# One exponential and a leaky step replaced by two exponentials and a maximum, with the written-out order of all five engines laid anew, in a graph kernel on one Trainium2 core

## The chip, the cores and the metric

The kernel runs on one NeuronCore of a Trainium2 chip. The metric is device time in microseconds (us) of one execution. Before the change it is 893.15 us, the median of three runs (892.59 to 893.81).

## The reference

32 graphs, each with node features x (256 x 256) and an adjacency matrix adj (256 x 256), pass through four layers. After each one, x becomes layernorm(x + layer(x)).

- Layer 0: two hypergraph convolutions on the 0/1 pattern H of adj, with a relu and a layer norm over 512 columns between them.
- Layer 1: three GCN layers, adj @ (x @ W) + b, with a relu after the first two.
- Layer 2: mean aggregate: relu([x, adj @ x / deg] @ W^T).
- Layer 3: attention, which is where the arithmetic changes:

```python
y = x @ w
s = y @ a
A = s[..., :, None] + s[..., None, :]
A = jnp.tanh(A / 8.0) * 8.0
A = jnp.where(A >= 0, A, 0.1 * A)          # the leaky step
A = jnp.exp(A) * A_shape
A = A / jnp.sum(A, axis=-1, keepdims=True)
A = A * jnp.sum(A_shape, axis=-1, keepdims=True)
out = A @ x @ w
```

All is in float32.

## The kernel before, in words

Each graph is a chain of small steps, and four graphs ("lanes" 0 to 3) are in flight at a time; 32 graphs make eight rounds of four. Every lane has its own SBUF buffers and two PSUM banks (`ps`, both halves also called `bank[q][0]` and `bank[q][1]`). A float32 product is made of three passes over operands split in a high and a low part: TensorE's helper (L366, L545 and L554 for three operand forms) multiplies high by high, high by low and low by high. ScalarE (ACT) makes the high part by a copy into the rounded type, VectorE (DVE) or GpSimd (POOL) makes the low part by subtraction. Where only the low part of one operand is late, a product is cut in two steps: "ya" does the passes that need high parts alone, "y" the last pass.

The order of the work is written out by hand for each engine. `STEPS_PE`, `STEPS_SC`, `STEPS_DV`, `STEPS_GP` give the steps of one graph on TensorE, ScalarE, VectorE and GpSimd, and `TURNS_..` is a string of digits: each digit plays the next step of that lane ("w" a step of the weights' set-up, from `ONCE_..`). `TURNS_SP` names the DMAs in order (a, x: loads of adj and x; t, b: a transposed block copy out to DRAM and home; o: the store). Each engine plays its list strictly in order, and each step waits for the steps it names (`after(step, q, it)`). From the second round to the seventh the strings repeat: one graph enters, one leaves, and every engine plays one pattern per graph, with the lanes rotated. This stretch is called a slot below.

The steps the prediction speaks of, by name, engine and line:

- X2 (PE L366), X2f (ACT L697, relu with bias, two instructions), X2h (ACT L649, high part), X2l (POOL L1071).
- S3a, S3 (PE), S3h (ACT L717), S3l (DVE L955), o3a, o3 (PE): the third GCN layer. o3 waits for S3l.
- V (DVE L934), Vh (ACT L649), Vl (POOL L1071), ya, y (PE L366): the last product of layer 0. ya waits for Vh, y waits for Vl.
- K (PE), Kh (ACT L681), dmax, drec, Dn (DVE, L850 to L858), Kl (DVE L863): of the next graph.
- sv (DVE L995), aggr3 (DVE L905), rs3 (POOL L1148), s8 (POOL L1155), x3 (ACT L625): scores and norm of layer 3's input.
- s_row (PE L586): the scores as a row. tanh (ACT L722, two instructions of 128x256), leaky (DVE L1001), exp (ACT L729, into PSUM bank 1), A (DVE L1006, times adj), Ah (ACT L665), Al (POOL L1071), Ra and R (PE L554): the attention. R waits for Al. x3h (ACT L642) is the high part of x3.
- w:sums (PE L393, L395): products with the column sums of the second weight, needed once; g2 (DVE L762) comes before them.

In a slot, TensorE's order around the scores is Pm, Pb, Ka, K, s_row, S3a, S3, ya, y, o3a, o3, Z, Ra, R, each of its own lane. ScalarE's is X2f, X2h, x3, Vh, tanh, Kh, S3h, x3h, exp, Ah. VectorE's is V, leaky, dmax, drec, S3l, Dn, Kl, A. GpSimd's is rsh, w_col, xl, rs3, s8, X2l, Vl, xb, x3l, Al.

Of the kernel before, what the change touches and what calls it, by code (L numbers as in the profile page):

```python
# [21 lines left out]
TURNS_SP = """w a0 w x0 a1 w w w w w w x1 w w w a2 w w w w w x2 a3 x3 t0 b0 a0 t1 b1 x0 o0 a1 t2 b2 x1 o1 t3 b3 a2 x2 o2
    t0 b0 a3 x3 o3 t1 b1 a0 x0 o0 t2 b2 a1 x1 o1 t3 b3 a2 x2 o2 t0 b0 a3 x3 o3 t1 b1 a0 x0 o0 t2 b2 a1 x1 o1 t3
    b3 a2 x2 o2 t0 b0 a3 x3 o3 t1 b1 a0 x0 o0 t2 b2 a1 x1 o1 t3 b3 a2 x2 o2 t0 b0 a3 x3 o3 t1 b1 a0 x0 o0 t2 b2
    a1 x1 o1 t3 b3 a2 x2 o2 t0 b0 a3 x3 o3 t1 b1 a0 x0 o0 t2 b2 a1 x1 o1 t3 b3 a2 x2 o2 t0 b0 a3 x3 o3 t1 b1 a0
    x0 o0 t2 b2 a1 x1 o1 a2 t3 b3 x2 o2 a3 x3 o3 t0 b0 t1 b1 t2 b2 t3 b3 o1 o0 o2 o3"""
# [1170 lines left out]
```

## Time and profile before

| | |
|---|---|
| median of three runs | 893.15 us |
| the profiled execution's own time | 895.85 us |
| its span, first to last instruction | 893.8 us |
| mean granted TensorE clock | 0.988 of full |
| busy TensorE, matmul / weight load | 97% / 94% of the span |
| busy VectorE, ScalarE, GpSimd | 83%, 75%, 70% |

Busy time of a TensorE matmul row overlaps with its neighbour's: rows of two matmuls show 0.40 us while the next row begins 0.24 us later. A row "PEld" is a weight load, and a wait for another engine stands in front of it. A row of an engine gives start, duration, engine, line, operation, output<-input, and in square brackets the idle time before it and what ended it.

### The profile page before, as it was taken

What the parts mean: (1) busy time and instruction counts of PE and PEld (TensorE: products, weight loads), DVE (VectorE), ACT (ScalarE), POOL (GpSimd) and SP (SyncE); (2) the same over time, 40 slices, a digit from 0 to 9 for tenths busy, and PEclk for the clock granted to TensorE, in tenths of its full rate; (3) what the DMA queues carried; (4) which work ended last, traced back from release to release, by engine and by line L of the source; (5) the groups of instructions that cost most, each with busy time, mean ns of one, the idle gap of its engine ahead of it and who ended that gap; (6) DMA issues with size and microseconds to landing.
All of it is one profiled execution on the core that took longest, in us unless ns stands there. A gap on an engine that the chain in (4) does not pass through costs nothing.

```text
span 893.8 us, 18740 instructions
## 1 busy us (share of the span) xinstructions
PE 869.8 (97%) x6762; PEld 838.6 (94%) x6762; DVE 738.1 (83%) x2263; ACT 671.7 (75%) x1319; POOL 630.0 (70%) x726
## 2 busy tenths in 40 slices
PE   7899999999999999999999999999999999999985
PEld 6899999999999999999999999999999999999984
DVE  3968888988888888888898888888888888877587
ACT  4666788777788777778877778877777887677665
POOL 5665777777777777777677777777777767766654
PEclk7999999999999999999999999999999999999989
DMA  7101111111011121101111101111110111111111
GB/s 205 55 25 36 48 37 59 61 59 47 28 47 60 60 61 48 48 30 55 61 60 60 40 33 48 60 61 59 48 48 26 60 61 61 48 36 37 36 36 48
DMA packets 51709, 46.82 MB, mean 52 GB/s; under 512 B 3362, under 2 KB 47138, under 8 KB 51618
## 3 DMA queue, kind: packets, MB, share of 16 engines
q1 hardware_dynamic: 51618, 45.63, 16.1%
q8 instruction: 54, 0.88, 0.4%
q14 instruction: 37, 0.30, 0.1%
HBM read 28.84 MB, written 16.78 MB: 51 GB/s over the span
## 4 chain that ended last, share of the span: by engine, by line
PE 86%; DVE 7%; ACT 4%; issue 1%; POOL 1%; DMA 0%; POOLq 0%; ACTq 0%; SPq 0%; DVEq 0%
PE ps L366 73%; PE ps L545 5%; PE ps L554 4%; PE ps L485 3%; DVE hid L1001 1%; DVE stats L896 1%; PE ps L586 1%; DVE op_low L870 1%; ACT cur L625 1%; DMA adj<-in_adjT_dram 0%; DVE hid L882 0%; ACT op_high L649 0%; DVE ps L980 0%; PE ps L393 0%; DVE tmp L1019 0%
## 5 line engine op out<-in xcount | busy, mean ns | idle before, releaser
L1071 POOL TENSOR_TENSOR rows_low<-cur,rows_high 128x512 fp32r<-128x512 f32 x128 | 153.8, 1201 | 68.6 <-ACT rows_high L642 38.3
L1148 POOL TENSOR_TENSOR small<-small,minus_half 128x2 f32<-128x2 f32 x160 | 111.0, 694 | 118.7 <-DVE small L905 112.9
L1071 POOL TENSOR_TENSOR op_low<-hid,op_high 128x512 fp32r<-128x512 f32 x96 | 123.7, 1289 | 43.0 <-ACT op_high L649 42.8
L687 ACT ACTIVATE op_high<-ps 128x512 fp32r<-128x512 f32 x160 | 95.6, 598 | 76.1 <-PE ps L366 45.1
L870 DVE TENSOR_TENSOR op_low<-ps,op_high 128x512 fp32r<-128x512 f32 x160 | 106.5, 666 | 11.6 <-ACT op_high L687 11.4
L625 ACT ACTIVATE cur<-tmp,small 128x256 f32<-128x256 f32 x128 | 70.0, 594 | 32.1 <-DVE small L914 32.1
L697 ACT ACTIVATE hid<-ps,c_t 128x256 f32<-128x256 f32 x128 | 53.6, 474 | 32.3 <-PE ps L366 32.3
L896 DVE BATCH_NORM_STATS2 stats<-tmp 128x6 f32<-128x256 f32 x192 | 71.6, 416 | 1.1
L914 DVE TENSOR_SCALAR small<-small 128x1 f32<-128x1 f32 x256 | 42.4, 207 | 32.5 <-POOL small L1148 32.3
L1001 DVE SCALAR_TENSOR_TENSOR hid<-hid 128x512 f32<-128x512 f32 x32 | 35.5, 1110 | 37.3 <-ACT hid L722 37.2
L649 ACT ACTIVATE op_high<-hid 128x512 fp32r<-128x512 f32 x96 | 60.7, 633 | 7.3 <-DVE hid L934 5.3
L642 ACT ACTIVATE rows_high<-cur 128x512 fp32r<-128x512 f32 x96 | 61.3, 639 | 1.9
L1071 POOL TENSOR_TENSOR big_low<-hid,big_high 128x512 fp32r<-128x512 f32 x32 | 41.4, 1293 | 19.5 <-ACT big_high L665 19.3
L366 PE MATMUL ps<-aT_high,rows_high 128*128 128x256 f32 x256 | 54.2, 294 | 0.0
L366 PE MATMUL ps<-C_high,op_high 128*128 128x256 f32 x256 | 53.7, 291 | 0.5 <-ACT op_high L649 0.5
L1134 POOL TENSOR_TENSOR tmp<-cur,b_t 128x512 f32<-128x512 f32 x32 | 53.0, 1657 | 0.0
L366 PE MATMUL ps<-aT_low,rows_high 128*128 128x256 f32 x256 | 51.7, 284 | 0.0
L366 PE MATMUL ps<-W2T_high,big_high 128*128 128x256 f32 x256 | 51.5, 283 | 0.0
L366 PE MATMUL ps<-W2T_low,big_high 128*128 128x256 f32 x256 | 51.5, 282 | 0.0
L366 PE MATMUL ps<-C_low,op_high 128*128 128x256 f32 x256 | 51.2, 282 | 0.0
L882 DVE SCALAR_TENSOR_TENSOR hid<-ps,small,b_t 128x512 f32<-128x512 f32 x64 | 47.5, 744 | 0.4 <-PE ps L366 0.2
L665 ACT ACTIVATE big_high<-hid 128x512 fp32r<-128x512 f32 x32 | 20.2, 632 | 35.4 <-DVE hid L1006 35.3
...
## 6 DMA issues: line engine op xcount, KB each, us to landing
...
```

The costliest lines, as they stand in the source:

```text
L366: last = nc.tensor.matmul(d, left[i][:, k, m * P:(m + 1) * P], right[j][:, k, 0:cols], start=opens and (i, j) == passes[0] and k == ks[0], ...
L625: last = nc.scalar.activation(dst[q][:, t, :], source[q][:, t, :], ACT.Identity, bias=col(q, NB)[:, t:t + 1], scale=col(q, RS)[:, t:t + 1])
L642: nc.scalar.activation(rows[q][0][:, :, 0:F], cur[q][:, :, :], ACT.Copy).then_inc(sc_done[q], 1)
L649: nc.scalar.activation(op[q][0][:, :, :], hid[q][:, 0:T, :], ACT.Copy).then_inc(sc_done[q], 1)
L687: nc.scalar.activation(op[q][0][:, :, :], bank[q][0], ACT.Copy).then_inc(sc_done[q], 1)
L697: last = nc.scalar.activation(hid[q][:, f, :], bank[q][1][:, f, :], ACT.Relu, bias=bias[:, f:f + 1])
L870: nc.vector.tensor_tensor(op[q][1][:, :, :], bank[q][0], f32(op[q][0][:, :, :]), ALU.subtract).then_inc(dv_done[q], 1)
L882: nc.vector.scalar_tensor_tensor(h512[q][:, t, :], ps[q][:, t, :], col(q, DN)[:, t:t + 1], b1_t[:, :], ALU.mult, ALU.add).then_inc(dv_done ...
L896: last = nc.vector.bn_stats(st(q, which)[:, t, 0:6], source[q][:, t, :])
L1071: return nc.gpsimd.tensor_tensor(dst, whole, f32(high), ALU.subtract)
L1134: nc.gpsimd.tensor_tensor(tmp[q][:, :, :], cur[q][:, :, :], b2_t[:, :, :], ALU.add)\
L1148: nc.gpsimd.tensor_tensor(col(q, RS), mv(q)[:, :, 1], minus_half[:, :], ALU.pow)\
```

## The change

Before, ScalarE's tanh was followed by the leaky step on VectorE, max(0.1 t, t), and one exponential with scale 8. Now ScalarE takes two exponentials of the tanh, exp(8 t) into PSUM bank 1 and exp(0.8 t) in place ("exl", a new step), and VectorE takes the larger of the two in PSUM ("mx"), then multiplies by adj. The exponential no longer waits for VectorE's leaky step; mx waits for exl, and A waits for mx on its own engine.

All five orders are rewritten. Those parts that the prediction uses:

- In a slot, ScalarE: X2f, X2h, x3, tanh, Vh, Kh, exp, S3h, exl, x3h, Ah. Further up, aTh stands between X1f and X1h.
- TensorE: Pm, s_row, Pb, Ka, K, S3a, S3, ya, y, and on as before.
- VectorE: V, dmax, drec, Dn, Kl, S3l, mx, A.
- GpSimd: rsh, rs3, w_col, s8, xl, X2l, Vl, xb, x3l, Al.
- Start: the loads of gamma, W2 and beta come first, then adj and x of graph 0, then W1; w:sums is TensorE's first step, ahead of Ka, K, Z of graph 0 (before: behind them); VectorE plays g2 first.
- End: s_row of the last round's lane 0 comes right behind X2, GT of other lanes and ahead of S3a of lane 3 (before: behind o3 of lane 3); between X2 and S3a of lane 3 stand GT and s_row (before: GTa, GT and agg); lane 3's x2B, bn2, aggr2 on VectorE are no longer cut by u, leaky, t3 and GTl of other lanes.

The diff, the strings cut to their first lines:

```diff
-ONCE_SP = """dW1, dbet, dw0, dW2, db1, dgam, dc2, da, dWT, dc1, dC1, dC3, db2, dw, dc3, dC2"""
-TURNS_SP = """w a0 w x0 a1 w w w w w w x1 w w w a2 w w w w w x2 a3 x3 t0 b0 a0 t1 b1 x0 o0 a1 t2 b2 x1 o1 t3 b3 a2 x2 o2
...
+ONCE_SP = """dgam, dW2, dbet, dW1, da, dw, dc2, db1, dc1, dC1, db2, dWT, dw0, dC3, dc3, dC2"""
+TURNS_SP = """w w w a0 x0 w w w w w a1 x1 w w w a2 w w x2 a3 w w w x3 t0 b0 a0 t1 b1 x0 o0 a1 t2 b2 x1 o1 a2 t3 b3 x2 o2
...
-TURNS_PE = """000w000110 0w00010011 1221120010 0112001001 2200200211 w211200120 1001133212 0131100303 3023231122
...
+TURNS_PE = """w000000001 1000w10101 122w112001 0011200100 1220020011 3121322020 1100031122 1013113300 2003231122
...
-STEPS_SC = """aTh, BHh, BHl, xh, Kh, Zh, hTh0, h, hTh1, Vh, x1, x1h, Z1h, X1f, X1h, S2h, X2f, X2h, S3h, x2, x2h, x2Th,
...
-TURNS_SC = """w000001110 1w2w1000w0 12w322w201 0121030031 3000021122 1001100120 1130001030 0221132131 0220310200
...
+STEPS_SC = """aTh, BHh, xh, BHl, Kh, Zh, hTh0, h, hTh1, Vh, x1, x1h, Z1h, X1f, X1h, S2h, X2f, X2h, S3h, x2, x2h, x2Th,
+    GTh, P1c, x3, tanh, exp, exl, x3h, Ah, Rh, out"""
...
+TURNS_SC = """0000w010w1 1120001222 30w1www201 0112033003 1000011212 2001130010 2311001000 2020113231 1022310020
...
-STEPS_DV = """HT, Be, dmax, drec, Dn, Kl, Zl, Upre1, Upre0, hTl0, bnh, aggrh, hTl1, V, t1, bn1, aggr1, nb1, Z1l, S2l, S3l,
-    degc, t2, x2B, bn2, aggr2, rdeg, nb2, GTl, u, t3, bn3, aggr3, sv, nb3, leaky, A, Rl, qinv, q, t4, bn4,
...
+STEPS_DV = """HT, Be, dmax, drec, Dn, Kl, Zl, Upre1, Upre0, hTl0, bnh, hTl1, aggrh, V, t1, bn1, aggr1, nb1, Z1l, S2l, S3l,
+    degc, t2, x2B, bn2, aggr2, nb2, rdeg, GTl, u, t3, bn3, aggr3, sv, nb3, mx, A, Rl, qinv, q, t4, bn4, aggr4,
...
-STEPS_GP = """aTl, Bel, w_col, xl, rsh, Vl, xb, rs1, x1l, x1b, X1l, X2l, rs2, x2l, x2Tl, rs3, s8, x3l, Al, rs4"""
...
+STEPS_GP = """Bel, aTl, w_col, xl, rsh, Vl, xb, rs1, x1l, x1b, X1l, X2l, rs2, x2l, x2Tl, rs3, s8, x3l, Al, rs4"""
...
@@ -725,8 +726,13 @@
 
             def exponential(q, it):
                 act.wait_ge(*after("x3", q, it))
-                act.wait_ge(*after("leaky", q, it))
+                act.wait_ge(*after("sv", q, it))
+                act.wait_ge(*after("tanh", q, it))
                 nc.scalar.activation(bank[q][1], hid[q][:, 0:T, :], ACT.Exp, scale=8.0).then_inc(sc_done[q], 1)
+
+            def exponential_of_leak(q, it):
+                act.wait_ge(*after("exp", q, it))
+                nc.scalar.activation(hid[q][:, 0:T, :], hid[q][:, 0:T, :], ACT.Exp, scale=0.8).then_inc(sc_done[q], 1)
 
             play(TURNS_SC, SC, ONCE_SC, {
                 "W1h": weight_high("W1", W1p[0][:, :, :], raw_W1), "C1h": weight_high("C1", Cp[0][0][:, :, :], raw_C[0]),
@@ -740,7 +746,7 @@
                 "hTh0": hidden_high(0), "hTh1": hidden_high(1), "Z1h": evacuate("Z1"),
                 "X1f": gcn("X1", c1_t), "S2h": evacuate("S2"), "X2f": gcn("X2", c2_t),
                 "S3h": s3_high, "GTh": evacuate("GT"), "x2Th": x2_turned_high, "Rh": evacuate("R"), "tanh": scores,
-                "exp": exponential, "x1": normalise(1, cur),
+                "exp": exponential, "exl": exponential_of_leak, "x1": normalise(1, cur),
                 "x2": normalise(2, cur), "x3": normalise(3, cur, banks1), "out": normalise(4, hid)})
 
 
@@ -996,13 +1002,12 @@
                                                           ALU.mult, ALU.mult, accum_out=col(q, SRAW)[:, t:t + 1])
                 last.then_inc(dv_done[q], 1)
 
-            def leaky(q, it):
-                dve.wait_ge(*after("tanh", q, it))
-                nc.vector.scalar_tensor_tensor(hid[q][:, 0:T, :], hid[q][:, 0:T, :], 0.1, hid[q][:, 0:T, :], ALU.mult,
-                                               ALU.max).then_inc(dv_done[q], 1)
+            def larger(q, it):
+                dve.wait_ge(*after("exl", q, it))
+                nc.vector.tensor_tensor(bank[q][1], bank[q][1], hid[q][:, 0:T, :], ALU.max).then_inc(dv_done[q], 1)
 
             def attention(q, it):
-                dve.wait_ge(*after("exp", q, it))
+                own(q, "mx", it)
                 nc.vector.tensor_tensor(A_[q], bank[q][1], a_buf[q][:, :, :], ALU.mult).then_inc(dv_done[q], 1)
 
             def r_over_deg(q, it):
@@ -1034,7 +1039,7 @@
                 "x2B": x2_blocks,
                 "degc": degree_max, "rdeg": degree_inverse, "u": mean_aggregate, "t3": t3,
                 "bn3": statistics("t3", WHOLE, banks1), "aggr3": aggregate("bn3", WHOLE), "nb3": shift(3),
-                "sv": raw_scores, "leaky": leaky, "A": attention,
+                "sv": raw_scores, "mx": larger, "A": attention,
                 "qinv": r_over_deg, "q": r_scale, "t4": t4,
                 "bn4": statistics("t4", WHOLE), "aggr4": aggregate("bn4", WHOLE), "nb4": shift(4)})
 
```

## Rows read from the trace of the kernel before

**Rows 1.** The page, busy time of each engine.

```profile
PE 869.8 (97%) x6762; PEld 838.6 (94%) x6762; DVE 738.1 (83%) x2263; ACT 671.7 (75%) x1319; POOL 630.0 (70%) x726
```

**Rows 2.** Windows: busy us (x instructions) by engine, TensorE clock, DMA.

```profile
100.00:200.00 100.00, 99.92 (x790) 96.64 (x789) 85.67 (x264) 77.99 (x154) 72.48 (x77) 1.00 0.16 52
600.00:700.00 100.00, 100.00 (x794) 97.06 (x793) 85.43 (x268) 77.38 (x152) 72.63 (x80) 1.00 0.16 51
...
855.00:886.50 31.50, 25.39 (x168) 22.90 (x166) 27.27 (x90) 21.40 (x44) 19.11 (x21) 0.89 0.06 19
```

**Rows 3.** Timeline of TensorE: s_row at two slots, 23 slots apart.

```profile
154.99 0.38 PE L586 MATMUL ps<-ident,small 128*128 128x128 f32 x2
...
762.99 0.38 PE L586 MATMUL ps<-ident,small 128*128 128x128 f32 x2
```

**Rows 4.** Timeline of the weight loads in one slot: y, o3a, o3, R.

```profile
421.86 0.55 PEld L366 LDWEIGHTS ps<-op_low,K_high 128*128 128x128 f32 x4
...
422.58 0.31 PEld L366 LDWEIGHTS ps<-rows_high,aT_low 128*128 128x128 f32 x2
422.99 0.30 PEld L366 LDWEIGHTS ps<-rows_low,aT_high 128*128 128x128 f32 x2
...
426.30 0.43 PEld L554 LDWEIGHTS ps<-big_low,rows_high 128*128 128x128 f32 x3
```

**Rows 5.** Timeline of ScalarE in that slot: X2f, Vh, tanh, Kh, exp.

```profile
417.20 0.84 ACT L697 ACTIVATE hid<-ps,c_t 128x256 f32<-128x256 f32 x2 [0.93 <-PE ps L366]
...
419.53 0.63 ACT L649 ACTIVATE op_high<-hid 128x512 fp32r<-128x512 f32 x1
420.07 0.82 ACT L722 ACTIVATE hid<-ps,small 128x256 f32<-128x256 f32 x2
420.78 0.60 ACT L681 ACTIVATE K_high<-ps 128x512 fp32r<-128x512 f32 x1
...
422.26 0.62 ACT L729 ACTIVATE ps<-hid 128x512 f32<-128x512 f32 x1
```

**Rows 6.** Timeline of GpSimd in that slot: rs3, Vl, Al.

```profile
417.50 0.69 POOL L1148 TENSOR_TENSOR small<-small,minus_half 128x2 f32<-128x2 f32 x1
...
420.24 1.29 POOL L1071 TENSOR_TENSOR op_low<-hid,op_high 128x512 fp32r<-128x512 f32 x1 [0.18 <-ACT op_high L649]
...
424.94 1.29 POOL L1071 TENSOR_TENSOR big_low<-hid,big_high 128x512 fp32r<-128x512 f32 x1 [0.55 <-ACT big_high L665]
```

**Rows 7.** Timeline of VectorE in that slot: S3l, A.

```profile
422.26 0.67 DVE L955 TENSOR_TENSOR rows_low<-ps,rows_high 128x512 fp32r<-128x512 f32 x1
...
423.51 0.69 DVE L1006 TENSOR_TENSOR hid<-ps,adj 128x512 f32<-128x512 f32 x1
```

**Rows 8.** Groups: leaky, exp, A; busy us, mean ns | idle before, releaser.

```profile
L1001 DVE SCALAR_TENSOR_TENSOR hid<-hid 128x512 f32<-128x512 f32 x32 | 35.5, 1110 | 37.3 <-ACT hid L722 37.2
...
L729 ACT ACTIVATE ps<-hid 128x512 f32<-128x512 f32 x32 | 19.7, 617 | 3.6 <-DVE hid L1001 3.5
...
L1006 DVE TENSOR_TENSOR hid<-ps,adj 128x512 f32<-128x512 f32 x32 | 21.9, 684 | 0.3
```

**Rows 9.** Waits of the weight loads, 100 to 740 us: total, times, longest.

```profile
PEld ps L366 <- ACT op_high L687: 4.1, 21, 0.2
```

**Rows 10.** Timeline of TensorE at the start: Ka, sums, U1a.

```profile
8.96 1.20 PE L366 MATMUL ps<-big_high,op_high 128*128 128x258 f32 x4 [3.40 <-issue]
...
15.62 3.58 PE L393 MATMUL ps<-gW,ones 128*128 128x256 f32 x8
...
20.58 0.81 PE L366 MATMUL ps<-W1T_high,op_high 128*128 128x512 f32 x2
```

**Rows 11.** Window at the start, columns as in rows 2.

```profile
9.00:19.00 10.00, 8.13 (x28) 7.15 (x29) 3.80 (x13) 6.32 (x14) 5.14 (x7) 0.50 0.90 237
```

**Rows 12.** Timeline of TensorE at the end: agga and P1 of lane 2.

```profile
856.75 0.50 PE L366 MATMUL ps<-WT_high,op_high 128*128 128x256 f32 x2 [1.07 <-ACT op_high L687]
...
859.56 0.77 PE L545 MATMUL ps<-WT_high,K_high 128*128 128x256 f32 x2 [1.60 <-DVE op_low L870]
```

More of the change, by code:

```diff
@@ L18 @@
 LEAST = 1.2e-38
-ONCE_SP = """dW1, dbet, dw0, dW2, db1, dgam, dc2, da, dWT, dc1, dC1, dC3, db2, dw, dc3, dC2"""
-TURNS_SP = """w a0 w x0 a1 w w w w w w x1 w w w a2 w w w w w x2 a3 x3 t0 b0 a0 t1 b1 x0 o0 a1 t2 b2 x1 o1 t3 b3 a2 x2 o2
[L23 to L26, printed above, removed]
+ONCE_SP = """dgam, dW2, dbet, dW1, da, dw, dc2, db1, dc1, dC1, db2, dWT, dw0, dC3, dc3, dC2"""
+TURNS_SP = """w w w a0 x0 w w w w w a1 x1 w w w a2 w w x2 a3 w w w x3 t0 b0 a0 t1 b1 x0 o0 a1 t2 b2 x1 o1 a2 t3 b3 x2 o2
+    a3 t0 b0 x3 o3 a0 t1 b1 x0 o0 a1 t2 b2 x1 o1 a2 t3 b3 x2 o2 a3 t0 b0 x3 o3 a0 t1 b1 x0 o0 a1 t2 b2 x1 o1 a2
+    t3 b3 x2 o2 a3 t0 b0 x3 o3 a0 t1 b1 x0 o0 a1 t2 b2 x1 o1 a2 t3 b3 x2 o2 a3 t0 b0 x3 o3 a0 t1 b1 x0 o0 a1 t2
+    b2 x1 o1 a2 t3 b3 x2 o2 a3 t0 b0 x3 o3 a0 t1 b1 x0 o0 a1 t2 b2 x1 o1 a2 t3 b3 x2 o2 a3 t0 b0 x3 o3 a0 t1 b1
+    x0 o0 a1 t2 b2 x1 o1 a2 t3 b3 x2 o2 a3 x3 o3 t0 b0 t1 b1 t2 b2 t3 b3 o0 o1 o2 o3"""
 STEPS_PE = """Ka, K, Z, U1a, U1, U0, hT0, hT1, Pa, Pm, Pb, ya, y, Z1a, Z1, X1a, X1, S2a, S2, X2a, X2, S3a, S3, o3a, o3,
@@ L29 @@
 ONCE_PE = """sums, sums2, vT"""
-TURNS_PE = """000w000110 0w00010011 1221120010 0112001001 2200200211 w211200120 1001133212 0131100303 3023231122
[11 rows of a table removed]
-    2331103131 3310222223 0301333002 1113122223 333"""
-STEPS_SC = """aTh, BHh, BHl, xh, Kh, Zh, hTh0, h, hTh1, Vh, x1, x1h, Z1h, X1f, X1h, S2h, X2f, X2h, S3h, x2, x2h, x2Th,
-    GTh, P1c, x3, tanh, x3h, exp, Ah, Rh, out"""
-ONCE_SC = """W1h, C1h, C3h, C2h, WTh, wh"""
-TURNS_SC = """w000001110 1w2w1000w0 12w322w201 0121030031 3000021122 1001100120 1130001030 0221132131 0220310200
[9 rows of a table removed]
-    2303311220 2013323303 3113221023 3320203111 0233223313 2110333132 1220002033 0213301113 2122212333 32331023"""
@@ L77 @@
[L77 to L79 removed]
[6 rows of a table removed]
[L86 removed]
+TURNS_PE = """w000000001 1000w10101 122w112001 0011200100 1220020011 3121322020 1100031122 1013113300 2003231122
[11 rows of a table added]
+    3213310332 3311120222 3310333002 1132121223 333"""
+STEPS_SC = """aTh, BHh, xh, BHl, Kh, Zh, hTh0, h, hTh1, Vh, x1, x1h, Z1h, X1f, X1h, S2h, X2f, X2h, S3h, x2, x2h, x2Th,
+    GTh, P1c, x3, tanh, exp, exl, x3h, Ah, Rh, out"""
@@ new lines @@
+ONCE_SC = """W1h, C1h, C2h, C3h, WTh, wh"""
+TURNS_SC = """0000w010w1 1120001222 30w1www201 0112033003 1000011212 2001130010 2311001000 2020113231 1022310020
[10 rows of a table added]
+    2310201233 2331011312 1222123231 3332033123"""
+STEPS_DV = """HT, Be, dmax, drec, Dn, Kl, Zl, Upre1, Upre0, hTl0, bnh, hTl1, aggrh, V, t1, bn1, aggr1, nb1, Z1l, S2l, S3l,
+    degc, t2, x2B, bn2, aggr2, nb2, rdeg, GTl, u, t3, bn3, aggr3, sv, nb3, mx, A, Rl, qinv, q, t4, bn4, aggr4,
+    nb4"""
+ONCE_DV = """g2, centre, W1l, bb, W2h, W2l, b2half, cWT, wsub, va, vs, vrow, vsum, vc"""
@@ L89, in names @@
+TURNS_DV = """w00w0000ww w10w10w022 000011110w ww1w000110 22223w1311 012ww10111 2210000001 0022223333 0120000003
[14 rows of a table added]
+    3222222003 1333331321 3111212320 2223130313 3320200010 3321111212 2132233323 33"""
+STEPS_GP = """Bel, aTl, w_col, xl, rsh, Vl, xb, rs1, x1l, x1b, X1l, X2l, rs2, x2l, x2Tl, rs3, s8, x3l, Al, rs4"""
+ONCE_GP = """C1l, C2l, C3l, WTl, wl"""
+TURNS_GP = """0000w11112 220200ww0w 00w1333011 3011100102 2200120021 2101020030 1123311323 3212311021 2130022030
[6 rows of a table added]
+    3221313220 33123"""
 def names(steps):
```

6 lines of the change are left out of this document (removed), and 81 rows, old and new, of tables (TURNS_DV, TURNS_GP, TURNS_PE, TURNS_SC).

## The prediction, made blind

> **What bounds the kernel now.** I read the page first: the matmuls cover 97% of the span, the next engine 83% [rows 1]. A mean over the span hides stages, so the windows come next. From 100 to 740 us TensorE shows 99.9 to 100% in every hundred, at full clock (the first and the last whole hundred: 790 and 794 matmuls) [rows 2]; only the first 50 us and the last 45 have holes. The order repeats there once per graph: s_row stands at 154.99 and, 23 slots on, at 762.99 [rows 3], so a slot is 608.00 / 23 = 26.43 us. The change leaves every TensorE instruction as it is. So its time is that of the slots, where only a wait put into TensorE's row costs, and that of the two ends.
>
> Is 100% really without a wait? A busy row overlaps its neighbour, so short waits don't show in it. The weight loads show them. y's four loads start at 421.86, and the pair that begins at 422.58 is the seventh and eighth from there, so a load takes 0.12 us [rows 4]. The next, o3's, is due at 422.82 and starts at 422.99. It waits for S3l, which ends at 422.26 + 0.67 = 422.93 [rows 7]. The lag from a releaser's end to the load is thus 0.06, and this slot holds one real wait of 0.17. y itself had room: Vl ends at 420.24 + 1.29 = 421.53 [rows 6], 0.33 ahead of its load, 0.27 of it free. R had none: Al ends at 424.94 + 1.29 = 426.23, R's load starts at 426.30 [rows 4, 6].
>
> **The arithmetic of the change.** Out go 32 leaky steps of 1110 ns, 35.5 us of VectorE; in come 32 maxima. The trace has no such maximum into PSUM; A reads the same PSUM bank and one SBUF tile in the same shape in 684 ns [rows 8], and I take that (bounds: 0.6, the pitch between such steps, and leaky's 1.11): 21.9 us, so VectorE falls from 738.1 to 724.5. ScalarE gets 32 exponentials more; the one that is there takes 617 ns [rows 8]: 671.7 + 19.7 = 691.4 us. Neither engine bounds a slot of 26.43, so by busy time alone this costs and brings nothing. The scores' chain gives up leaky (1.11) and gets exl (0.62) and mx (0.68) in front of A, 0.2 more, with two crossings between engines fewer. Tanh and exp ran without a table being exchanged between them, so a second exp should need none. No DMA is added. On SP the load of adj is moved ahead of t and b; it waits for A, which VectorE plays before the x2B that t waits for, so it holds nothing up. So the count of instructions decides nothing. The order does.
>
> **In a slot: Vh behind tanh.** X2f starts when TensorE's X2 is done (ScalarE sat idle 0.93 before it), and from there ScalarE runs without a gap. Before: X2f 417.20, Vh 419.53, tanh 420.07, Kh 420.78 [rows 5]. Now tanh comes ahead of Vh. Its two instructions hold the engine from 420.07 to 420.78, 0.71 us. Vh moves later by that, Vl on GpSimd stands behind it and starts as soon as Vh is done, and ends at 421.53 + 0.71 = 422.24 (X2l, played before it, is later too, but ends by 420.6 as I place it). y can load at 422.30, and TensorE, which plays in order, has been there since 421.86: a wait of 0.44 in each slot, with everything behind it on TensorE queued. Nothing relaxes it, as the path starts from a TensorE step and ends at one.
>
> What it gives back: o3's wait of 0.17 goes, if S3l is less than 0.44 later than before. S3l is now played behind dmax, drec, Dn and Kl; they wait for Kh, which keeps its place and ends at 421.38. I put S3l at 422.5 to 423.15, 0.22 later. So the slot grows by 0.44 - 0.17 = 0.27. The second path agrees: mx follows S3l, A starts at about 423.8 in place of 423.51 [rows 7], Ah and Al are 0.3 later, and Al's end near 426.5 just meets R's load at 426.30 + 0.27. s_row is another: it stands 12 products (1.4 us) earlier, and rs3, which started at 417.50 [rows 6] behind xl, is moved ahead of xl and w_col; my placing leaves TensorE about 0.15 short at s_row. That lies between X2 and y as well, and is contained in the 0.44, not added to it. In the new order tanh stands directly before Vh 25 times: 25 x 0.27 = **+6.7 us**. Bounds: 0 (the wait is hidden) and 25 x 0.44 = 11.
>
> **The start.** Before, Ka starts at 8.96 after 3.40 us of idle TensorE, and w:sums stand between Z and U1a, from 15.62 to 20.58: 4.96 us [rows 10], most of it at the clock's lower level of 1.2 GHz (granted clock 0.50 from 9 to 19 us [rows 11]). Now the sums come first, into that idle time. Best case: all 4.96 leave the path. Worst: they hold Ka back by as much as they free. They can fill 3.4 us of idle, but graph 0's adj now lands behind W2 and gamma, and VectorE plays g2 ahead of the incidence step; I take 0.6 off for that: **-2.8 us**. The clock is a matter of its own. It fell after TensorE's idle time up to 8.96. With the sums in that gap it may not fall, or fall later; that is inside the range. The Trainium skill, "TensorE: Matmul & The Clock Gate", section "What's actually happening", says that the slow level is the default and that activity releases it; by that rule alone the first steps could all run at 2.4 GHz and the start would bring some 2 us more, near the best case. The trace agrees in that the fall came after idle time and ended while the sums ran; what a shorter idle time does, no row shows.
>
> **The end.** In 855 to 886.5 TensorE is busy 25.39 of 31.5 us and the mean clock is 0.89 [rows 2]. Two waits of 1.07 and 1.60 stand there [rows 12], after which it works at half clock for a while. The new order puts other lanes' products into both places, and lane 3's x2 path on VectorE is no longer cut by four steps of others: I take 4.3 off (2.7 of waits, 1.6 of slow clock). Against it: between X2 and S3a of lane 3 stood 16 products, 1.9 us; now there are 6, 0.7 us, while X2f (0.84), a tanh put in between (0.71) and X2h (0.63) with their hand-offs take about 2.6. That is a wait of 1.9, and 0.7 more behind it at S3 and X1: +2.6. Sum **-1.7 us**, bounds -4.3 and +1.
>
> **Sum.** 6.7 - 2.8 - 1.7 = +2.2 us. The profiled execution has a span of 893.8 and a time of 895.85, 2.7 above the median of 893.15; all terms are from it. It would become 898.1 with a span of 896.0, and the median 893.15 + 2.2 = **895.4 us**.
>
> **Rivals.**
> 1. *The wait at y is swallowed* (the other side: faster). ScalarE waits of up to 0.2 us stand before weight loads 21 times [rows 9] without a hole in the matmuls, so the pipeline can hide some. It decides if 0.27 or less of the 0.44 reaches the products: then the slot stays at or near 26.43 and only the ends count: 893.15 - 4.5 = 888.7. For it: those rows. Against: they stand behind products of 512 columns, and o3's 0.17 behind products of 256 was not hidden. Chance 0.23.
> 2. *S3l is late as well.* If o3 waits after y has waited (S3l over 0.44 later), the 0.17 doesn't come back: 25 x 0.17 = 4.3 more, 899.7. Against it: Kh's place. Chance 0.10.
> 3. *The sums only change places.* The first loads are late, TensorE idles as long as before, the clock falls, and Ka waits behind slow sums: the 2.8 are lost, 898.2. For it: Ka can't start until the sums are done, and they now need W2, the largest load. Chance 0.12.
> 4. *The change does nothing that counts*: leaky was off the path, its maximum is too, ends and slots balance: 893. Chance 0.07.
>
> My forecast has 0.48, itself spread from 893 to 897.5.
>
> **Numbers.** About 0.2% (1.8 us) is what a measurement of this kernel can tell from no change. Slower than 894.9: 0.32 of the forecast, 0.10 of the second rival, 0.10 of the third: 0.52. Within: 0.13 + 0.02 + 0.06: 0.21. Faster than 891.4: 0.22 of the first rival, 0.03 of the forecast, 0.02 of the others: 0.27. The range goes from the first rival's value to the second's: 888.5 to 900. The likeliest case alone: 893 to 897.5.
>
> **What would show it.** The distance between s_row of successive graphs: 26.70 (forecast), 26.43 (first rival), 26.87 (second). Weight loads of y waiting for GpSimd's L1071 in some 25 places, 0.4 each, and no wait of o3 for S3l. The maximum near 0.68, VectorE near 724, ScalarE near 691 us busy. U1a of graph 0 at about 17.8. No waits of 1.07 and 1.60 after 855, one of nearly 2 before S3a of lane 3. Wrong it would be if the slot is at or below 26.43, or if tanh, not X2f, is what ScalarE waits for.

## The result, and the profile after

The changed kernel takes 902.43 us (median of 4 executions, 901.26 to 902.77) where the kernel before takes 892.87 beside it (892.21 to 893.81): a ratio of 1.0104, interval 1.0091 to 1.0116, slower by 9.6 us. The prediction said 895.4 with a range from 888.5 to 900. The direction is right, the size is not, and the time lies outside the range.

The profiled execution took 902.19 us with a span of 900.1, 6.3 more than the profiled one of before on both counts. The medians differ by more, because the profiled execution of before took longer than its kernel's median (895.85 against 893), while that of after is at its median.

The page and four windows, columns as in [rows 2]:

```profile
PE 871.1 (97%) x6762; PEld 836.1 (93%) x6762; DVE 733.6 (82%) x2263; ACT 684.0 (76%) x1351; POOL 616.6 (69%) x726
```

```profile
100.00:200.00 100.00, 99.43 (x782) 95.77 (x781) 85.14 (x265) 78.61 (x156) 70.08 (x76) 1.00 0.17 54
600.00:700.00 100.00, 99.59 (x786) 95.99 (x785) 84.12 (x263) 77.96 (x156) 70.45 (x81) 1.00 0.16 49
855.00:886.50 31.50, 25.69 (x187) 24.25 (x188) 24.97 (x80) 25.29 (x53) 18.74 (x21) 0.95 0.11 35
9.00:19.00 10.00, 4.85 (x30) 4.20 (x29) 6.39 (x17) 3.94 (x7) 1.56 (x4) 1.00 0.70 187
```

TensorE still reads as over 99% busy, but plays 782 and 786 matmuls in a hundred microseconds where it played 790 and 794. That is the slot, and s_row gives its length, at the two places that answer to [rows 3] (timeline of TensorE):

```profile
150.92 0.43 PE L587 MATMUL ps<-ident,small 128*128 128x128 f32 x2
...
764.84 0.32 PE L587 MATMUL ps<-ident,small 128*128 128x128 f32 x1
```

613.92 / 23 = 26.69 us, against 26.43. The weight loads of one slot (they answer to [rows 4]), then ScalarE, GpSimd and VectorE [rows 5 to 7]:

```profile
421.63 0.31 PEld L367 LDWEIGHTS ps<-op_high,K_low 128*128 128x128 f32 x2
422.22 0.54 PEld L367 LDWEIGHTS ps<-op_low,K_high 128*128 128x128 f32 x4 [0.28 <-POOL op_low L1076]
422.69 0.30 PEld L367 LDWEIGHTS ps<-rows_high,aT_high 128*128 128x128 f32 x2
422.93 0.31 PEld L367 LDWEIGHTS ps<-rows_high,aT_low 128*128 128x128 f32 x2
423.17 0.31 PEld L367 LDWEIGHTS ps<-rows_low,aT_high 128*128 128x128 f32 x2
...
426.49 0.55 PEld L555 LDWEIGHTS ps<-big_low,rows_high 128*128 128x128 f32 x4
```

```profile
417.14 0.84 ACT L698 ACTIVATE hid<-ps,c_t 128x256 f32<-128x256 f32 x2 [0.93 <-PE ps L367]
...
419.45 0.84 ACT L723 ACTIVATE hid<-ps,small 128x256 f32<-128x256 f32 x2
420.16 0.64 ACT L650 ACTIVATE op_high<-hid 128x512 fp32r<-128x512 f32 x1
420.68 0.61 ACT L682 ACTIVATE K_high<-ps 128x512 fp32r<-128x512 f32 x1
421.16 0.62 ACT L731 ACTIVATE ps<-hid 128x512 f32<-128x512 f32 x1
421.68 0.62 ACT L718 ACTIVATE rows_high<-ps 128x512 fp32r<-128x512 f32 x1
422.16 0.66 ACT L735 ACTIVATE hid<-hid 128x512 f32<-128x512 f32 x1
```

```profile
420.88 1.29 POOL L1076 TENSOR_TENSOR op_low<-hid,op_high 128x512 fp32r<-128x512 f32 x1 [0.63 <-ACT op_high L650]
...
425.15 1.29 POOL L1076 TENSOR_TENSOR big_low<-hid,big_high 128x512 fp32r<-128x512 f32 x1 [0.55 <-ACT big_high L666]
```

```profile
422.39 0.68 DVE L961 TENSOR_TENSOR rows_low<-ps,rows_high 128x512 fp32r<-128x512 f32 x1
422.99 0.69 DVE L1007 TENSOR_TENSOR ps<-ps,hid 128x512 f32<-128x512 f32 x1
423.71 0.69 DVE L1011 TENSOR_TENSOR hid<-ps,adj 128x512 f32<-128x512 f32 x1
```

From X2f's start tanh (L723) now comes 2.31 later and Vh 3.02 later (before: Vh 2.33), Vl (L1076) ends at 420.88 + 1.29 = 422.17, and y's load starts at 422.22 where the pitch of 0.24 puts it at 421.87: a wait of 0.35. o3's load follows the one before it by the pitch, without the 0.17.

But other paths arrive at the same time. S3l ends at 422.39 + 0.68 = 423.07; with the prediction's lag of 0.06, o3 could load at 423.13 and loads at 423.17. Al ends at 425.15 + 1.29 = 426.44, 0.05 ahead of R's load at 426.49. S3h ends at 421.68 + 0.62 = 422.30, 0.33 earlier than its load at 422.69 needs. None of the three depends on y in this slot. Had y not waited, o3 would have waited 0.31 for S3l in its place, by an estimate from these rows. The waits of the weight loads from 100 to 740 us, next to [rows 9]:

```profile
PEld ps L367 <- POOL op_low L1076: 6.8, 22, 0.4
PEld ps L367 <- ACT op_high L688: 4.1, 21, 0.2
...
PEld ps L587 <- POOL small L1160: 0.5, 2, 0.2
```

The start, TensorE (compare [rows 10]): the sums (L394, L396), Ka (L367), K's low-part products, U1a.

```profile
6.55 1.97 PE L394 MATMUL ps<-gW,ones 128*128 128x256 f32 x8 [0.93 <-DVE gW L768]
8.36 1.89 PE L396 MATMUL ps<-raw_W,bet 128*128 128x256 f32 x8
9.89 0.84 PE L367 MATMUL ps<-big_high,op_high 128*128 128x258 f32 x4
...
13.08 0.52 PE L367 MATMUL ps<-K_high,rows_high 128*128 128x256 f32 x2 [1.87 <-DVE K_low L869]
...
18.06 0.70 PE L367 MATMUL ps<-W1T_high,op_high 128*128 128x512 f32 x2 [3.27 <-ACT op_high L688]
```

And the last forty-five microseconds of TensorE: S3a of lane 3, and R of lane 1.

```profile
856.47 0.50 PE L367 MATMUL ps<-C_high,op_high 128*128 128x256 f32 x2 [1.50 <-ACT op_high L650]
...
879.56 0.60 PE L555 MATMUL ps<-big_high,rows_high 128*128 128x256 f32 x2 [3.48 <-ACT big_high L666]
```

**Three stages.** The profiled span can be cut at s_row of the fourth graph and of the twenty-seventh (23 slots on). The start then ends at 154.99 before and at 150.92 after, -4.1; the slots take 608.00 and 613.92, +5.9; the end, to the last instruction, takes 893.8 - 762.99 = 130.8 and 900.1 - 764.84 = 135.3, +4.5. But s_row itself stands 12 products earlier in the new order, so this cut counts 12 products to the end which before counts to the start. The first matmul of y in the same two slots stands behind the same products in both kernels. Before, then after:

```profile
157.59 0.64 PE L366 MATMUL ps<-op_low,K_high 128*128 128x256 f32 x4
...
765.59 0.64 PE L366 MATMUL ps<-op_low,K_high 128*128 128x256 f32 x4
```

```profile
155.25 0.74 PE L367 MATMUL ps<-op_low,K_high 128*128 128x256 f32 x4
...
769.16 0.74 PE L367 MATMUL ps<-op_low,K_high 128*128 128x256 f32 x4
```

Cut here, the start is 2.3 shorter, the 23 slots are 5.9 longer (613.91 against 608.00), and the end is 2.7 longer (130.9 against 128.2). Together +6.3. The start and the slots are near what was forecast; the end has the other sign.

### The profile page after: what moved, and what is told of

Its sections match the earlier page's. It is cut to its first block, busy times and chain, and to the rows that moved or that the text cites. A ratio compares the mean times of both kernels' runs of the same rounds, so it can differ in the third digit from the quotient of the medians.

```text
span 900.1 us, 18772 instructions
## 1 busy us (share of the span) xinstructions
PE 871.1 (97%) x6762; PEld 836.1 (93%) x6762; DVE 733.6 (82%) x2263; ACT 684.0 (76%) x1351; POOL 616.6 (69%) x726
## 4 chain that ended last, share of the span: by engine, by line
PE 77%; ACT 13%; POOL 4%; DVE 2%; issue 1%; SPq 1%; DMA 1%; POOLq 0%; ACTq 0%; DVEq 0%
PE ps L367 64%; PE ps L546 5%; PE ps L555 5%; POOL op_low L1076 4%; ACT op_high L650 3%; PE ps L486 3%; ACT cur L626 3%; ACT hid L698 3%; ACT hid L723 2%; DMA adj<-in_adjT_dram 1%; SPq L312 1%; SPq L305 0%; ACT op_high L688 0%; DVE hid L888 0%; DVE tmp L1024 0%
## 5 line engine op out<-in xcount | busy, mean ns | idle before, releaser
L1076 POOL TENSOR_TENSOR rows_low<-cur,rows_high 128x512 fp32r<-128x512 f32 x128 | 152.5, 1192 | 63.3 <-ACT rows_high L643 59.4
L1076 POOL TENSOR_TENSOR op_low<-hid,op_high 128x512 fp32r<-128x512 f32 x96 | 124.7, 1300 | 71.3 <-ACT op_high L650 71.3
L698 ACT ACTIVATE hid<-ps,c_t 128x256 f32<-128x256 f32 x128 | 53.6, 474 | 29.7 <-PE ps L367 29.7
L650 ACT ACTIVATE op_high<-hid 128x512 fp32r<-128x512 f32 x96 | 61.1, 638 | 10.3 <-DVE hid L940 9.2
L928 DVE SCALAR_TENSOR_TENSOR big_low<-ps,big_high 128x512 fp32r<-128x512 f32 x64 | 43.8, 685 | 19.2 <-ACT big_high L712 19.2
L367 PE MATMUL ps<-aT_high,rows_high 128*128 128x256 f32 x256 | 53.6, 291 | 0.4 <-ACT rows_high L643 0.4
L367 PE MATMUL ps<-C_high,op_high 128*128 128x256 f32 x256 | 51.8, 284 | 1.8 <-ACT op_high L650 1.8
L940 DVE SCALAR_TENSOR_TENSOR hid<-ps,small,bb_t 128x256 f32<-128x256 f32 x64 | 28.0, 479 | 29.8 <-PE ps L367 29.6
L1076 POOL TENSOR_TENSOR big_low<-hid,big_high 128x512 fp32r<-128x512 f32 x32 | 41.4, 1294 | 14.8 <-ACT big_high L666 14.6
L367 PE MATMUL ps<-C_low,op_high 128*128 128x256 f32 x256 | 51.4, 282 | 0.0
L367 PE MATMUL ps<-W2T_high,big_high 128*128 128x256 f32 x256 | 51.3, 282 | 0.0
L367 PE MATMUL ps<-W2T_low,big_high 128*128 128x256 f32 x256 | 51.3, 282 | 0.0
L367 PE MATMUL ps<-aT_low,rows_high 128*128 128x256 f32 x256 | 51.1, 281 | 0.0
L367 PE MATMUL ps<-W2T_high,big_low 128*128 128x256 f32 x256 | 48.1, 290 | 0.0
```

The source lines that it names most:

```text
L367: last = nc.tensor.matmul(d, left[i][:, k, m * P:(m + 1) * P], right[j][:, k, 0:cols], start=opens and (i, j) == passes[0] and k == ks[0], ...
L650: nc.scalar.activation(op[q][0][:, :, :], hid[q][:, 0:T, :], ACT.Copy).then_inc(sc_done[q], 1)
L698: last = nc.scalar.activation(hid[q][:, f, :], bank[q][1][:, f, :], ACT.Relu, bias=bias[:, f:f + 1])
L1076: return nc.gpsimd.tensor_tensor(dst, whole, f32(high), ALU.subtract)
```

## The experiments

All were timed beside the kernel before. A turn string is shown here by the names that its digits play in one slot, with the lane.

| kernel | median us | ratio, interval | slot | start / end, cut at y |
|---|---|---|---|---|
| changed kernel | 902.4 | 1.0104 (1.0091 to 1.0116) | 26.69 | 155.3 / 130.9 |
| vh_first | 910.8 | 1.0192 (1.0172 to 1.0212) | 26.98 | 157.0 / 131.2 |
| vh_s3h_first | 909.1 | 1.0167 (1.0150 to 1.0185) | 26.99 | 155.3 / 131.0 |
| vh_s3h_row | 901.8 | 1.0090 (1.0073 to 1.0107) | 26.71 | 157.4 / 130.9 |
| four_swaps | 904.2 | 1.0121 (1.0103 to 1.0139) | 26.80 | 154.1 / 131.0 |
| exps_in_old_order | 917.4 | 1.0271 (1.0251 to 1.0291) | 27.21 | 160.3 / 130.3 |
| exps_ahead_old_turns | 908.9 | 1.0173 (1.0154 to 1.0192) | 26.79 | 159.7 / 131.0 |
| tanh_first_in_old | 907.2 | 1.0153 (1.0133 to 1.0172) | 26.98 | 159.5 / 125.7 |
| new_turns_no_leak | 898.3 | 1.0056 (1.0037 to 1.0075) | 26.68 | 156.2 / 128.5 |
| old_turns_no_leak | 885.9 | 0.9915 (0.9900 to 0.9930) | 26.28 | 155.9 / 123.2 |
| s3l_ahead_in_old | 896.5 | 1.0035 (1.0022 to 1.0048) | 26.53 | 157.0 / 126.8 |
| s8_ahead_in_new | 903.1 | 1.0108 (1.0090 to 1.0126) | 26.69 | 156.0 / 130.6 |
| kernel before | 893.0 | 1 | 26.43 | 157.6 / 128.2 |

Slot, start and end are read from each profiled execution as above. The start moves by itself: in three kernels with the same new turns up to there (old_end, the changed kernel and old_end_kept, below) it ends at 153.9, 155.3 and 156.5. So does the end: new_start_alone, below, has the end of the kernel before, and takes 127.0 for it in place of 128.2. Both columns are thus good to a little over 1 us.

**Is it Vh's place?** vh_first puts the one exchange back that the prediction blamed:

```diff
 ScalarE, in each slot (changed kernel)
-x3.2  tanh.2  Vh.0  Kh.1  exp.2  S3h.3  exl.2  x3h.2
+x3.2  Vh.0  tanh.2  Kh.1  exp.2  S3h.3  exl.2  x3h.2
```

> The changed kernel with one swap, 25 times: on ScalarE Vh stands ahead of tanh again. Theory (y waits for Vl because tanh stands ahead of Vh): the 22 waits of 0.4 for L1076 ahead of y go. If nothing else is late by then, the slot falls from 26.70 by 0.44 to 26.26 and the time to about 891.4; if another wait of o3's old size (0.17) takes over, the slot is 26.43 and the time 895.7. Rival (tanh is what must be early: exp, exl, mx, A and Al come later by 0.5 and R waits instead): the slot stays within 0.1 of 26.70 and the time within 2.5 of 902.4, with waits of R's loads for Al in place of y's.

It got 8.4 slower. y's waits are gone, and two others stand in their place (weight loads, 100 to 740 us):

```profile
PEld ps L367 <- ACT rows_high L718: 6.1, 23, 0.3
PEld ps L367 <- DVE rows_low L961: 5.5, 23, 0.2
```

Both the theory and its rival fall. Vh first pushes tanh, Kh and exp back, and S3h stands behind exp: o3 waits for S3h, then for S3l. So the next runs undo the other moves of the slot, one more each time.

```diff
 ScalarE (vh_s3h_first, vh_s3h_row, four_swaps)
-x3.2  tanh.2  Vh.0  Kh.1  exp.2  S3h.3  exl.2  x3h.2
+x3.2  Vh.0  tanh.2  Kh.1  S3h.3  exp.2  exl.2  x3h.2
 TensorE (vh_s3h_row, four_swaps)
-s_row.2  Pb.0  Ka.1  K.1
+Pb.0  Ka.1  K.1  s_row.2
 VectorE (four_swaps)
-drec.1  Dn.1  Kl.1  S3l.3  mx.2
+drec.1  S3l.3  Dn.1  Kl.1  mx.2
```

> The changed kernel with two swaps in each slot: on ScalarE Vh ahead of tanh (25 times) and S3h ahead of exp. vh_first showed that with Vh ahead alone, the third matrix product o3 waits 0.27 for S3h and 0.24 for S3l, in a slot of 26.96. Theory (S3h was late because exp had been put ahead of it): both waits go, the slot is 26.45 and the time about 896.2 (902.4 less 25 times 0.25). Rival (exp, now 0.5 later, makes mx, A and Al late instead, as exl only started when exp had ended): the slot stays within 0.1 of 26.96, the time within 2.5 of 910.8, with waits ahead of R for Al.

> The kernel of vh_s3h_first, and on TensorE s_row goes back behind Pb and K of the next lane (25 times), where the kernel before has it. Theory (s_row was moved ahead only so that tanh could start earlier, it makes Pb and so V 0.3 late, and TensorE waits 0.13 for it): a slot 0.1 to 0.2 shorter than vh_s3h_first, 26.25 to 26.35, time about 892.5. Rival (tanh now waits for s_row, 419.7 against 419.45 in the slot read, and the chain tanh, exp, exl, mx, A, Al is late instead): no shorter than vh_s3h_first, or up to 0.3 longer, 896 to 904.

> The changed kernel with its slot's turns back in the old order in four places: Vh ahead of tanh, S3h ahead of exp, s_row behind K, and on VectorE S3l ahead of Dn and Kl. vh_s3h_row left one wait in the slot, o3's for S3l (0.33), whose turn stood behind Kl. Theory (each of the four moves was made for the others, and with all four undone nothing of the slot's 0.27 is left, exponentials or not): slot 26.43, time 902.4 less 25 times 0.27, 895.7. Rival (exp, exl, mx and A now end too late for Al, and R waits for it): slot 26.6 to 26.9, time 900 to 907, with waits of R's loads for L1076.

vh_s3h_first removed the wait for S3h and none of the time: all of it came back at S3l (23 waits of 0.55); slot and time are its rival's. The move of s_row gave 0.28 a slot, which left S3l with 0.32; it ended at 26.71, not at the 26.3 of its theory. And four_swaps, in the old order in all four places, is at 26.80, with o3 free and this in its place:

```profile
PEld ps L555 <- POOL big_low L1076: 6.8, 23, 0.3
```

That is R waiting for Al, the rival of that expectation. The four moves do belong together, but with two exponentials the old places don't bring 26.43 back. The slot agrees with that of exps_ahead_old_turns below (26.79), where everything else is in the old order too. The chain tanh, exp, exl, mx, A, Ah, Al is then what is late.

**The arithmetic alone.** exps_in_old_order and exps_ahead_old_turns leave every turn of the kernel before, but for the steps exchanged:

```diff
 both: VectorE
-V.0  leaky.2  dmax.1  drec.1  S3l.3  Dn.1  Kl.1  A.2
+V.0  dmax.1  drec.1  S3l.3  Dn.1  Kl.1  mx.2  A.2
 exps_in_old_order: ScalarE
-x3h.2  exp.2  Ah.2
+x3h.2  exp.2  exl.2  Ah.2
 exps_ahead_old_turns: ScalarE
-x3h.2  exp.2  Ah.2
+exp.2  exl.2  x3h.2  Ah.2
```

> The arithmetic alone: the kernel before, its leaky step taken out, exl right behind exp, and the maximum right ahead of A, every other turn as before. Theory (the chain exp, exl, mx, A, Al sets when R may start, as Al ended 0.1 ahead of R before): Al comes later by 0.5 for exl and 0.6 for mx, so R waits about 1.1 in each of 25 slots, slot 27.5, time about 920. Rival (the freed VectorE turn of 0.65 and the slack of R hide it): slot 26.4 to 26.5, time within 3 of 893.

> The arithmetic alone, better placed than in exps_in_old_order: the kernel before, exp and exl ahead of x3h instead of behind it, the maximum right ahead of A, all other turns old. Theory (the slot of 27.2 there came from A standing behind x3h's 0.5 and exl's 0.5; with x3h behind, exl ends at about 422.9 and A can start 0.1 to 0.2 after mx's turn): slot 26.43 to 26.5, the end 1 to 2 longer than before's, time 894 to 897. Rival (mx on VectorE behind K_low still pushes A and Al by 0.6): slot 26.7 to 26.9, time 900 to 906.

The first came out as its theory said, somewhat smaller (27.21, not 27.5); R's loads wait 0.3 for Al 24 times, and 0.5 more for nothing that the profile shows. Of the second the rival held for the slot: 26.79, with 24 waits of R's loads for Al, 0.3 each. Its time, 908.9, lies above the rival's 900 to 906, as start and end are 2.1 and 2.8 longer than before. So even ahead of x3h, two exponentials in place of leaky cost 15.9 us in the old turns. The prediction had counted the chain as 0.2 longer and free.

**Tanh ahead of Vh, in the kernel before,** is the prediction's own mechanism by itself:

```diff
 ScalarE (kernel before, 26 times)
-x3.2  Vh.0  tanh.2  Kh.1
+x3.2  tanh.2  Vh.0  Kh.1
```

> The kernel before, leaky step and all, with tanh ahead of Vh (26 times) and nothing else. Theory (Vh is what y needs; the prediction's term by itself): tanh can start only when s_row is there, at about 419.75 in the slot of before, so Vh starts 1.0 later, Vl ends at about 422.5, y waits 0.6, and o3's wait of 0.17 goes: slot 26.85 to 26.9, time 903 to 905. Second size (as the prediction had it, 0.27 a slot): 899.7. Rival (y's wait is swallowed, slot 26.43 to 26.5): 893 to 895.

26.98 and 907.2 (its theory said at most 26.9 and 905): the mechanism is real and twice the predicted size when nothing else moves, since tanh waits for s_row. Some 0.36 of it is y's wait for Vl and 0.24 ya's for Vh.

**Turns and arithmetic apart.** Two kernels leave the leak out: A multiplies exp(8x), the 0.1 branch is not computed. One has the new turns without exl and mx, the other the old ones without leaky.

```diff
 new_turns_no_leak (changed kernel): ScalarE, VectorE
-exp.2  S3h.3  exl.2  x3h.2
+exp.2  S3h.3  x3h.2
-S3l.3  mx.2  A.2
+S3l.3  A.2
 old_turns_no_leak (kernel before): VectorE
-V.0  leaky.2  dmax.1
+V.0  dmax.1
```

> The changed kernel with exl and mx left out: the leak is not computed, A multiplies exp(8x) alone; every turn that is left stands where the changed kernel has it. It measures what the new turns cost by themselves. Theory (y waits because tanh stands ahead of Vh, whatever follows tanh): slot still 26.65 to 26.70, time 898 to 901, what falls being the end, where exl and mx lie on the path of each lane. Rival (the slot's 0.27 is the longer chain, and the turns only move it): slot 26.4 or less, time 893 or less.

> The kernel before with its leaky step left out (A multiplies exp(8x) alone), every other turn as before: the floor of the old turns. Theory (o3's wait of 0.17 for S3l comes from leaky's 1.15 on VectorE just ahead of it, and exp stands behind x3h so that nothing else gains): slot 26.26, end 1 shorter, time 887.5 to 889.5. Rival (leaky was covered everywhere): slot 26.43, time within 1 of 893.

The weight loads of new_turns_no_leak, 100 to 740 us:

```profile
PEld ps L364 <- POOL op_low L1065: 6.8, 22, 0.3
...
PEld ps L584 <- POOL small L1149: 0.4, 2, 0.2
```

The first is the changed kernel's line again (6.8, 22 times), with no second exponential and no maximum. So y's wait comes of the turns alone, as predicted. The old turns without leaky are at 26.28: leaky's share of the old slot was 0.15. Their end was expected to be 1 shorter and is 5.0 shorter. All differences of the profiled stages, cut at y, in us:

| | start | 23 slots | end | sum |
|---|---|---|---|---|
| leaky in the old turns (before, less old_turns_no_leak) | +1.7 | +3.6 | +5.0 | +10.3 |
| two exponentials in the old turns (exps_ahead_old_turns, less the same) | +3.7 | +11.9 | +7.8 | +23.4 |
| two exponentials in the new turns (changed, less new_turns_no_leak) | -0.9 | +0.2 | +2.5 | +1.8 |
| new turns, without either (new_turns_no_leak, less old_turns_no_leak) | +0.2 | +9.3 | +5.2 | +14.8 |

The sum of the third and fourth row less the first is the change: +6.3. By medians: leaky 7.1, exponentials 23.0 and 4.1, turns 12.5. The first row is too large in the start and in the end: of its 1.7 in the start 1.05 are there at graph 0's U1a (20.58 against 19.53), before any leaky step has run, and the end of before is 1.2 longer in its profile than in that of new_start_alone, with the same turns and steps (the granted clock is 0.50 from 860 to 865 in the one, from 866 to 868 in the other). And the parts don't simply add: at the end, two exponentials cost 7.8 in the old turns and 2.5 in the new ones, so that with them the end takes 131.0 in the old turns and 130.9 in the new.

**The end and the start.** Five kernels were spliced: turns of one kernel up to a place, of the other behind it.

```diff
 all engines
-the changed kernel's turns to the end
+old_end, old_end_kept:  behind lane 2's readout of round 5, the turns of the kernel before
+four_swaps_old_end:     the same, in front of it four_swaps
-the changed kernel's turns from the beginning
+old_start:              up to lane 2's readout of round 1, the turns of the kernel before
 kernel before
+new_start_alone:        up to there, the turns of the changed kernel
```

> The changed kernel, whose turns from lane 2's readout of round 5 on are those of the kernel before (the two exponentials and the maximum stay). Theory (the last round's turns cost the 4.5 that the span gained between 765 and its end, over slots and start): the time falls to about 897.9, without the wait of 2.4 for L675 near 812 and with s_row of the last lane about 4 to 6 earlier. Rival (it is the longer chain exp, exl, mx ahead of A, four times at the end where little other work hides it): the time stays within 1.5 of 902.4, and each drained lane shows TensorE waiting for Ah or Rh for more than before.

> old_end again, now with the steps of each lane from round 5's lane 2 on in the old order too (in old_end only the lanes' sequence was the old one, so that exp and exl stood ahead of x3h, and aTl and Bel, BHl and xh were exchanged). exps_in_old_order took 132.9 from its 27th readout to its end, the kernel before 130.8, the changed kernel 135.3. Theory (of the end's 4.5, the exponentials are 2.1 and the turns 2.4): time 900.0, 133 from the 27th readout on. Rival (the joint or the new slots' state costs it again, as in old_end): 904 or more.

> four_swaps with the old turns from lane 2's readout of round 5 on, as in old_end_kept. There the end itself was 131.6 from the 27th readout on, in place of 135.3, but the joint and the old slots with late exponentials took 6.1. Theory (the turns of the end cost 3.7, and with slots alike on both sides of the joint it comes out): 892.0, under the kernel before by 1. Rival (a joint costs 4 to 5 whatever stands on its sides, as the order of the lanes' loads differs too): 896 or more.

> The changed kernel, whose turns up to lane 2's readout of round 1 are those of the kernel before. Theory (the new start gains what the two profiled executions show, 4.1 at the fourth readout): the time rises to about 906.5. Rival (the profiled execution of the kernel before was 2.7 above its median, and that lay in the start, so the gain in the medians is 1.4 only): about 903.8. Second rival (no gain at all in the start, within 0.5 of 902.4).

> The kernel before, leaky step and all, with the new turns of its start only (up to lane 2's readout of round 1; leaky behind V). Theory (the new start gains 4.1 against a profiled execution, and the medians show it whole): 888.9. Rival (the profiled execution of before was 2.7 above its median there): 891.6. Second rival (the gain hangs on the leaky step being gone from VectorE): 893 or more.

They took 906.2, 905.7, 909.3, 986.6 and 899.4: none came out as its theory had it, as a joint costs more than what it was to show. The rivals that said so (904 or more for old_end_kept, 896 or more for four_swaps_old_end) held. In old_end_kept the slot at the joint is 30.6 instead of 26.7 (3.9 lost), and the slots behind it are 27.2 long. In new_start_alone the slot at the joint is 31.95. old_start's slots behind the joint are 30.7 long, with waits of 2.1 for the high part of a normed x (ScalarE L642), whose cause stays open. Their times say nothing on the stages, but their traces do in places. The end itself, from y of the 27th graph, is 129.0 in old_end_kept and 130.9 in four_swaps_old_end, against 130.9 in the changed kernel: with two exponentials the old end is worth 0 to 2. The start, up to y of the fourth graph, is 158.7 in old_start against 155.3, and 158.4 in new_start_alone against 157.6: with leaky in it, the new start's gain isn't there.

Where the end's turns lose time is seen in new_turns_no_leak (TensorE):

```profile
815.54 0.72 PE L364 MATMUL ps<-big_high,op_high 128*128 128x258 f32 x4 [2.37 <-ACT big_low L672]
...
857.13 0.50 PE L364 MATMUL ps<-C_high,op_high 128*128 128x256 f32 x2 [1.49 <-ACT op_high L647]
...
878.96 0.47 PE L552 MATMUL ps<-big_high,rows_high 128*128 128x256 f32 x2 [2.73 <-ACT big_high L663]
```

The first is Ka of the last graph; the s_row of that slot comes 29.7 after the one ahead of it, in place of 27.0. It waits for the entering graph's first steps on ScalarE, and these stand behind Vh of lane 2, which waits for V (in the kernel before they stand ahead of it):

```profile
810.20 0.63 ACT L647 ACTIVATE op_high<-hid 128x512 fp32r<-128x512 f32 x1 [4.60 <-DVE hid L933]
```

The second is S3a of lane 3. The third is R of lane 1: its Ah waits for A, which on VectorE stands behind three steps of lane 3 and one of lane 0, all of them behind A in the kernel before (in the changed kernel Ah also stands behind exl of lane 2, and the wait is 3.48). Together they are 6.6 of the 8.2 that TensorE waits in this end; in that of old_turns_no_leak it waits 5.0 at other places, and the end is 5.2 shorter. The waits explain 3.2 of that; the rest stays open. That each wait is a cost of its own was not tried by moving it.

**Two small moves,** each to take one wait away:

```diff
 s3l_ahead_in_old (kernel before): VectorE
-leaky.2  dmax.1  drec.1  S3l.3
+leaky.2  S3l.3  dmax.1  drec.1
 s8_ahead_in_new (changed kernel): GpSimd
-rs3.2  w_col.1  s8.2
+rs3.2  s8.2  w_col.1
```

> The kernel before with one change of turns on VectorE: S3l straight behind leaky, ahead of dmax and drec (24 times). Theory (o3's wait of 0.17 for S3l is what is left of leaky in the slot; old_turns_no_leak had 26.28 without it): S3l starts at about 422.0 in place of 422.26, the slot is 26.28 and the time 893.0 less 23 times 0.15, 889.5, under both kernels. Rival (dmax and drec come 0.5 later, so Dn and K_low do, and Z waits for K_low instead): slot 26.43 or more, 893 or more.

> The changed kernel with one change of turns on GpSimd: s8 straight behind rs3, ahead of the two w_col (25 times). Theory (TensorE's wait ahead of s_row, 0.13, is for s8, and it is part of the slot's 0.27 beside y's): s_row comes 0.13 earlier, the slot is 26.55 to 26.60 and the time 899.2. Rival (y waits for Vl, which hangs on tanh and not on s_row, so that y's wait grows by what s_row's shrinks): slot 26.69, time within 1.5 of 902.4, y's waits 0.44 in place of 0.31.

s3l_ahead_in_old is at 26.53 and 896.5. o3's wait is gone, and R waits for Al in 23 places, 0.2 each: Kl and A are 0.1 to 0.2 later and Al had no room. A third outcome, neither the theory nor the rival's wait. s8_ahead_in_new leaves slot (26.69) and time where they were: s_row's wait is contained in the path to y, as the prediction had placed it. (y's own wait did not grow to the 0.44 of that expectation: it is 0.27 in a slot read, and S3's last pass now waits some 0.1 for X2l.) No version with the whole computation was found that beats the kernel before.

## Why the prediction was wrong

By its own steps, on the profiled executions:

- **The slot, +6.7.** Measured +5.9 over 23 slots, 6.4 over 25; 26.69 against 26.70 forecast. y's wait for Vl is 0.35 in the slot read (0.44 said), o3's wait is gone, and s_row's 0.15 has no cost of its own. The wait is real and comes of the turns (new_turns_no_leak). But the size is not the price of that one exchange: undone, it gives nothing back, since S3l and Al arrive with no more than 0.04 to spare, and the exchange pushes back S3h, which had 0.33. The prediction had seen one of these, Al just meeting R's load, and took it as agreement, not as a second limit.
- **"So the count of instructions decides nothing."** This sentence fails as a statement on the change's parts. The prediction compared busy times with the slot and called the chain 0.2 longer. In the old turns the exponentials cost 15.9 us more than leaky had. The new turns are what keeps them off the path, at 12.5 of their own. It did not spoil the slot's term, because that was read from the new order as a whole.
- **The start, -2.8.** Measured -2.3 at y of the fourth graph, and U1a of graph 0 stands at 18.06, 2.5 earlier, with 17.8 forecast. The sums run from 6.55 to 10.25 in the idle time, and the granted clock from 9 to 19 us is 1.00 in place of 0.50 [rows 11], the full 2.4 GHz. By the rule that the prediction takes from the Trainium skill, "TensorE: Matmul & The Clock Gate", section "What's actually happening", that activity releases the clock, some 2 us more would have come; the clock was there, the 2 us were not. Something else held U1a: it waits 3.27 for ScalarE's Zh, which stands behind aTh of the next graph, and that waits for the load of adj:

```profile
16.80 0.63 ACT L633 ACTIVATE aT_high<-adj 128x512 fp32r<-128x512 f32 x1 [4.96 <-DMA adj<-in_adjT_dram]
```

Nor is the full clock sure. In old_end_kept, with the same turns up to there, the granted clock is 0.53 from 18 to 20 us and 0.62 from 20 to 22, and its start is 1.3 longer than the changed kernel's.

- **The end, -1.7, bounds -4.3 and +1.** This step failed: +2.7. The waits of 1.07 and 1.60 are gone [rows 12] and the one before S3a of lane 3 is there (1.50 where 1.9 was said, and 0.16 and 0.43 behind it where 0.7 was said). But the step looked at two places only, those where before waited, and took the rest of the last 130 us as equal. There the new turns have 2.4 at Ka of the last graph, 3.5 before R of lane 1, and a slot of 29.66. They could be looked for in the order given, as A of lane 1 behind t3 and bn3 of lane 3. Rows of before can't show them, so the upper bound should have stood well over +1. The second exponential and the maximum had no term in the end's sum either; in the new turns they are 2.5 of it.
- **The base.** The prediction took the 2.7 between the profiled execution and the median as constant. In the profiled executions the change is +6.3, in the medians +9.3 (902.43 against 893.15). The kernel before ran from 891.6 to 896.0 beside these experiments, so its profiled one was at the long edge. Of these 55 executions 13 had a mean granted clock of 0.988, as the profiled one has, and took 895.05 to 895.93; of the other 42, only two took over 894.1. So the 2.7 go with a lower clock somewhere. In the profiled one it is 0.50 in the start (9 to 19) and in the end (860 to 864); which of the two a shorter execution lacks is open.

The miss of 7.0 is thus 4.4 from the end, -0.8 and +0.5 from slots and start, and 2.9 from the base.

The rivals: the first (the wait swallowed) fell, slot 26.69. The second (S3l late as well) fell in the changed kernel, but it is what vh_first shows. The third fell by the clock and by U1a, the fourth by the time. Of the signs, the maximum is at 0.69 as said, ScalarE at 684 (691 said), VectorE at 733.6 (724 said). Busy times count overlapping rows once: at its place exp starts at 421.16 while Kh runs to 421.29, so sums of durations miss by what the steps' packing changes.
